# Another order for the pieces of a state-space scan and for the strips among attention scores

**Trace summary.** How to read it: one execution, slowest core, us unless ns; L and a number is a source line. 1 busy time by engine, 2 the same in 40 slices (tenths; PEclk the granted TensorE clock), 3 DMA queues, 4 the chain that set the end, 5 groups by cost and what they waited for, 6 DMA issues and landing times.

```text
span 284.4 us, 6539 instructions; the slowest of 8 cores (281.4 to 284.4 us)
## 1 busy us (share of the span) xinstructions
PE 229.9 (81%) x2512; PEld 144.1 (51%) x2512; DVE 218.8 (77%) x509; ACT 162.0 (57%) x293; POOL 72.4 (25%) x120
## 2 busy tenths in 40 slices
PE   1688697796968876774943899999999899999993
PEld 1465464473646455332400454434444438889993
DVE  2597791979999999799999778897888623568554
ACT  4437607459656964342200588898889694636210
POOL 9001727355773798500000120101010100000000
PEclk9997868699999999767575799999999999999999
DMA  5950006100000436112325750000000000000000
GB/s 107 247 118 5 2 6 137 41 9 7 7 0 6 108 102 173 26 43 57 95 75 128 254 195 0 2 3 1 2 2 2 0 2 0 0 2 2 21 0 18
DMA packets 26643, 14.28 MB, mean 50 GB/s; under 512 B 13332, under 2 KB 25236, under 8 KB 26228
## 3 DMA queue, kind: packets, MB, share of 16 engines
q1 hardware_dynamic: 26612, 13.86, 18.7%
HBM read 11.04 MB, written 3.60 MB: 51 GB/s over the span
## 4 chain that ended last, share of the span: by engine, by line
PE 40%; POOL 19%; issue 16%; DVE 16%; ACT 6%; DMA 1%; SPq 0%; POOLq 0%; DVEq 0%; ACTq 0%
PE bank L1509 9%; PE bank L1522 9%; DVE row_max L1681 9%; POOL x_pad L657 8%; POOL x_to L667 6%; PE bank L1492 5%; PE bank L1538 5%; DVE row_max L1685 4%; PE bank L1442 4%; POOL x_dt L650 2%; POOL x_ds L662 2%; PE bank L1005 1%; DMA w_modT<-in_wmod 1%; ACT seg_mix L1609 1%; PE bank L1450 1%
## 5 line engine op out<-in xcount | busy, mean ns | idle before, releaser
L1609 ACT ACTIVATE seg_mix<-bank 128x1024 f32<-128x1024 f32 x64 | 62.3, 1026 | 23.5 <-PE bank L1492 23.0
L1685 DVE TENSOR_REDUCE row_max<-bank 128x1 f32<-128x512 f32 (+1 forms) x72 | 46.1, 683 | 6.7 <-PE bank L1442 6.3
L1442 PE MATMUL bank<-k,q 64*128 64x512 bf16 (+1 forms) x160 | 34.5, 403 | 11.4 <-DVE row_max L1681 10.5
L1509 PE MATMUL bank<-seg_mix,v 128*32 128x256 f32 x512 | 34.3, 385 | 0.0
L1681 DVE TENSOR_REDUCE row_max<-bank 128x2 f32<-128x1024 f32 (+1 forms) x28 | 32.4, 1211 | 0.0
L1492 PE MATMUL bank<-q,k 64*128 64x256 bf16 x256 | 26.7, 277 | 0.8 <-ACT seg_mix L1609 0.7
L1636 POOL CAST max_rows<-neg_max 128x8 bf16<-128x8 f32 x8 | 1.7, 218 | 97.1 <-DVE neg_max L1693 97.1
L1743 DVE TENSOR_TENSOR seg_rhs<-seg_rhs,bank 128x512 f32<-128x512 f32 x16 | 11.0, 687 | 16.7 <-ACT seg_rhs L1594 15.3
L657 POOL TENSOR_TENSOR x_pad<-rows,dt 32x256 f32<-32x256 f32 x32 | 23.1, 721 | 2.0
L1594 ACT ACTIVATE seg_rhs<-bank 128x512 f32<-128x512 f32 x16 | 9.6, 597 | 23.5 <-PE bank L1522 23.4
L801 DVE SCALAR_TENSOR_TENSOR conv<-pre,conv_w,conv 128x256 f32<-128x256 f32 x48 | 22.1, 519 | 0.4 <-ACT conv L489 0.4
(11 more groups left out here) (204 smaller groups left out, 452.8 us busy)
## 6 DMA issues: line engine op xcount, KB each, us to landing
k<-k_stack SPq DMA_DIRECT2D x3, 512.0 KB, 4.7
q<-q_stack SPq DMA_DIRECT2D x4, 256.0 KB, 4.7
x_pad<-in_w_T SPq DMA_DIRECT2D x1, 1024.0 KB, 8.0
xc<-in_w_T SPq DMA_DIRECT2D x1, 1024.0 KB, 11.2
x_to<-in_w_T SPq DMA_DIRECT2D x1, 1024.0 KB, 13.2
seg_rhs<-in_neg_delta SPq DMA_DIRECT2D x4, 192.0 KB
k_stack<-qk_part SPq DMA_DIRECT2D x4, 192.0 KB, 2.1
x_all<-in_u_own SPq DMA_DIRECT2D x1, 512.0 KB, 6.0
```

The lines of the kernel that those rows point to most:

```text
L1442: last = MM(bank[:, bank_of[entry] + beside, i * (end - begin):(i + 1) * (end - begin)], q[half_rows(odd), pair, queries(of, slice(t * P, ...
L1509: last = MM(bank[32 * h:32 * h + 32, 6, 0:COLS], v_pad[:, kt, u % QUADS * HEADS + h, :], probs[:, n % RING, slot_of(h), :], start=(kt == 0 ...
L1609: A(probs[:, n % RING, :, :].rearrange("p h s -> p (h s)"), bank[:, 2 * (n % 2):2 * (n % 2) + 2, :].rearrange("p k s -> p (k s)"), ACT.Exp ...
L1685: V.tensor_reduce(row_max[:, of, r, t * HEADS + heads.start:t * HEADS + heads.stop:heads.step], frm.rearrange("p (h s) -> p h s", h=len(he ...
```

**Starting point.**

- time, 3 runs: 289.1 us median (288.56 to 301.13)
- the profiled execution: 286.26 us, span of its slowest core 284.4 us
- TensorE busy: 229.9 us (81%)
- VectorE busy: 218.8 us (77%)
- ScalarE busy: 162.0 us (57%)
- GpSimd busy: 72.4 us (25%)
- scale_state (L673) idle before it, ended by the use_state matmul L1075: 30.5 us in 8 times, longest 6.7 us
- a strip's maximum on VectorE, L1681: 1211 ns each, 28 times
- store of a part of k (k_stack), and load of k, to landing: 2.1 us, 4.7 us

**Task.**

```python
h = layernorm(x) * (1 + ca) + sa                  # x: 4 x 1024 x 128
zxbcdt = h @ in_proj_w.T
z, xBC, dt = split(zxbcdt)
dt = softplus(dt + dt_bias); A = -exp(A_log)
xBC = silu(causal_conv4(xBC) + conv_b); x_, B, C = split(xBC)
y = ssd_chunked(x_ * dt, A * dt, B, C, chunk=32)  # 32 heads of 8, state of 128
y = layernorm(y) * ln_w * silu(z)
x = x + ga * (y @ out_proj_w.T)
h = layernorm(x) * (1 + cb) + sb
h = h + attention(rmsnorm(h)) @ wo.T              # 16 heads of 8, softmax over 1024 keys
h = h + top2_of_8_experts(rmsnorm(h))
x = x + gb * h
```

**Change tried.** Every table of planned times has new values. No piece is added, dropped or given to another engine. The sorted order of GpSimd's pieces stays what it was; those of TensorE, VectorE and ScalarE change. Some that change on TensorE: `use_state(1)` stood behind `diagonal(0)(1)` and ahead of the x projection of the third turn, and now stands ahead of the first and behind the second. `use_state(2)` stood behind `turn_g(0)` and `project_out(0)`, and now stands ahead of both. The z projection of the last turn moves from ahead of `use_state(4)` to behind it. On VectorE, `second_rest(3)` stood behind 18 of the 24 early strips and stands behind 19.

```diff
-FILL_AT = (97.3, 99.6, 99.8, 100.7, 103.1, ...)
-READ_AT = (99.4, 100.7, 101.8, 102.9, 105.4, ...)
+FILL_AT = (104.9, 105.9, 107.5, 107.8, 109.9, ...)
+READ_AT = (106.3, 107.4, 109.1, 110.3, 111.4, ...)
...
-        {"xn": (5.0, 20.2, 34.0, 54.2),
-         "bc": (7.7, 23.8, 36.1, 55.5),
-         "cs": (11.2, 29.7, 45.1, 70.1),
-         "g": (49.7, 74.1, 89.4, 105.6),
-         "out": (51.5, 75.8, 92.3, 107.3),
+        {"xn": (8.0, 21.3, 40.4, 61.6),
+         "bc": (11.6, 29.4, 41.9, 66.1),
+         "cs": (19.0, 34.0, 50.8, 76.8),
+         "g": (57.9, 79.8, 96.5, 109.3),
+         "out": (59.5, 81.4, 98.0, 110.8),
...
-         "x": (12.1, 27.0, 41.4, 62.4),
-         "sums": (15.6, 30.1, 45.7, 68.7),
-         "z": (18.0, 33.0, 48.0, 71.0),
+         "x": (13.7, 31.4, 45.2, 67.8),
+         "sums": (19.5, 36.1, 51.3, 74.7),
+         "z": (22.1, 39.5, 54.1, 80.4),
...
-             ((4.4, 19.8, 31.0, 53.2), normalise_x),
+             ((6.6, 18.7, 24.3, 47.1), normalise_x),
...
-             ((10.0, 28.6, 41.2, 65.6), dt_last),
-             ((12.7, 33.1, 47.0, 72.7), split_sums),
+             ((17.2, 32.3, 49.5, 71.5), dt_last),
+             ((19.8, 39.1, 53.1, 78.8), split_sums),
...
-             ((68.2, 87.4, 104.8, 121.7), first_rest),
-             ((77.6, 89.0, 110.1, 124.6), second_rest),
-             ((24.9, 38.2, 54.8, 56.7, 76.3, 81.6, 84.1, 90.3), mix_heads(0)),
-             ((26.8, 42.5, 55.9, 61.1, 76.9, 82.2, 89.5, 94.5), mix_heads(1)),
-             ((36.4, 43.2, 57.4, 62.0, 79.3, 84.9, 91.0, 96.6), decay_y_off),
-             ((37.8, 46.5, 55.5, 66.7, 75.9, 83.7, 92.2, 98.0), add_state),
-             ((39.3, 45.7, 59.7, 64.8, 82.9, 86.2, 92.6, 98.4), add_y)],
+             ((74.2, 94.3, 108.5, 129.9), first_rest),
+             ((86.4, 96.2, 116.4, 131.6), second_rest),
+             ((30.1, 44.2, 58.5, 62.2, 80.6, 86.9, 89.4, 93.1), mix_heads(0)),
+             ((33.4, 47.6, 60.2, 65.6, 81.5, 87.5, 91.4, 98.8), mix_heads(1)),
+             ((40.9, 48.3, 63.1, 68.8, 84.6, 90.3, 96.7, 102.2), decay_y_off),
+             ((42.3, 50.7, 58.1, 67.7, 82.2, 89.1, 95.8, 105.2), add_state),
+             ((42.6, 51.0, 68.0, 74.8, 88.3, 92.3, 98.0, 104.1), add_y)],
...
-             ((20.7, 22.9, 37.3, 47.1, 57.8, 67.1, 78.4, 84.3), turn),
-             ((19.3, 26.6, 44.7, 51.1, 56.4, 77.3, 79.3, 86.7), difference(0)),
-             ((19.7, 27.9, 50.6, 54.6, 59.2, 77.9, 80.1, 91.9), difference(1)),
-             ((31.7, 40.1, 52.4, 59.6, 71.8, 80.6, 87.2, 95.6), use_state),
-             ((26.4, 39.8, 57.0, 61.1, 76.7, 83.4, 90.3, 93.3), diagonal(0)),
-             ((31.5, 43.3, 57.6, 62.2, 77.7, 83.7, 90.5, 95.3), diagonal(1)),
+             ((25.7, 34.5, 43.6, 53.0, 61.9, 69.3, 82.8, 90.1), turn),
+             ((25.1, 40.8, 50.2, 58.6, 63.7, 76.3, 84.4, 88.4), difference(0)),
+             ((27.4, 44.7, 55.1, 59.0, 74.1, 79.1, 87.9, 95.5), difference(1)),
+             ((37.8, 46.3, 55.6, 64.3, 77.3, 85.5, 93.3, 100.0), use_state),
+             ((33.3, 48.1, 60.5, 68.8, 82.4, 88.9, 95.1, 99.0), diagonal(0)),
+             ((35.7, 48.5, 61.2, 70.5, 84.9, 89.3, 96.1, 99.6), diagonal(1)),
```

More of the change, by code:

```diff
@@ L36 @@
 UNITS = HALVES * QUADS
[L38 to L41, removed]
+FILL_AT = (104.9, 105.9, 107.5, 107.8, 109.9, 111.8, 112.1, 112.7, 115.0, 116.1, 118.2, 119.9, 121.5, 122.1,
+           124.4, 124.8, 125.1, 126.3, 126.9, 128.0, 129.1, 130.3, 132.1, 133.8)
+READ_AT = (106.3, 107.4, 109.1, 110.3, 111.4, 113.7, 114.8, 116.9, 118.6, 119.7, 120.8, 122.0, 123.1, 124.2,
+           125.3, 126.5, 127.6, 128.7, 130.5, 132.0, 133.2, 134.3, 135.4, 136.6)
 AFTER_MAX = 3
@@ L117, in state_space_and_qkv @@
     USES_AT = (
-        {"xn": (5.0, 20.2, 34.0, 54.2),
-         "bc": (7.7, 23.8, 36.1, 55.5),
-         "cs": (11.2, 29.7, 45.1, 70.1),
-         "g": (49.7, 74.1, 89.4, 105.6),
-         "out": (51.5, 75.8, 92.3, 107.3),
-         "n2": (63.9, 83.9, 99.2, 115.0),
-         "qv": (66.1, 85.7, 102.4, 118.4)},
-        {"dt": (6.1, 22.1, 36.9, 57.2),
-         "x": (12.1, 27.0, 41.4, 62.4),
-         "sums": (15.6, 30.1, 45.7, 68.7),
-         "z": (18.0, 33.0, 48.0, 71.0),
-         "k": (66.7, 86.3, 102.0, 116.7)})
+        {"xn": (8.0, 21.3, 40.4, 61.6),
[3 more added lines that the diff above has]
+         "out": (59.5, 81.4, 98.0, 110.8),
+         "n2": (70.9, 89.7, 104.5, 120.9),
+         "qv": (72.1, 91.9, 106.2, 122.6)},
+        {"dt": (8.7, 28.3, 42.9, 63.1),
+         "x": (13.7, 31.4, 45.2, 67.8),
+         "sums": (19.5, 36.1, 51.3, 74.7),
+         "z": (22.1, 39.5, 54.1, 80.4),
+         "k": (72.9, 92.8, 107.0, 125.8)})
     number = [{(use, u): n for n, (_, use, u) in enumerate(sorted((at, use, u) for use, places in uses.items()
@@ L427, in load_qk @@
             sp.dma_start(keep["q"][:, :, of_q], q_pairs[:, :, of_q]).then_inc(q_loaded[v], 16)
[L429 to L432, removed]
+        run([((21.5, 41.0, 55.0, 80.7), build_segments),
+             ((43.0, -34.9, -1.9, 29.4), late_loads),
+             ((82.7, 93.9, 108.1, 126.9), store_qk),
+             ((87.1, 98.9, 119.1, 134.4), load_qk)])
     def scalar(act):
@@ L610, in second_part @@
             nc.scalar.copy(qk_part[:, 1, :], qk_rest[:]).then_inc(part1_ready, 1)
[L612 to L634, removed]
@@ new lines, in scalar @@
+        run([((8.9, 26.4, 40.6, 62.3), modulate),
+             ((15.7, -7.6, 25.4, 56.7), other_rstd),
+             ((12.4, -19.3, 13.7, 45.0), negate_A),
+             ((13.8, 32.0, 44.4, 68.3), copy_channels(0, 'bc', slice(2, 4))),
+             ((12.3, 30.2, 44.3, 65.2), softplus_exp),
+             ((16.3, 33.6, 49.4, 69.7), copy_channels(1, 'x', slice(0, 2))),
+             ((15.2, 31.3, 45.9, 68.1), softplus_ln),
+             ((21.5, 37.9, 53.2, 79.0), decay),
+             ((23.5, 41.5, 59.3, 81.6), silus),
+             ((53.6, 76.6, 94.4, 105.5), rstd_of_y),
+             ((55.4, 77.8, 95.4, 106.1), scale_y),
+             ((58.7, 80.6, 97.3, 110.1), copy_gT),
+             ((63.9, 84.0, 100.7, 113.8), rstd_of_x1),
+             ((65.8, 86.5, 102.4, 118.7), rms_of_h2),
+             ((67.4, 87.6, 103.5, 119.8), scale_h2),
+             ((71.2, 90.3, 105.0, 121.7), copy_n2T),
+             ((73.4, 93.2, 107.2, 124.5), first_part),
+             ((73.1, 93.0, 108.0, 126.8), copy_v),
+             ((81.1, 95.0, 114.3, 130.6), second_part),
+             ((27.7, 35.8, 46.5, 56.6, 62.8, 71.9, 84.5, 91.3), copy_rows),
+             ((25.9, 42.9, 50.9, 61.3, 66.9, 83.0, 85.8, 92.0), exponential(0)),
+             ((31.5, 46.0, 57.1, 61.8, 77.2, 83.5, 90.7, 97.8), exponential(1)),
+             ((36.4, 47.2, 65.4, 72.5, 85.2, 88.5, 96.4, 98.3), copy_y)])
@@ L675, in scale_state @@
                                ALU.mult).then_inc(state_scaled, 1)
-        run([((18.1, 33.5, 41.8, 54.1, 61.6, 73.6, 82.4, 89.8), inputs_of_tile),
-             ((32.8, 41.2, 53.5, 61.0, 73.0, 81.7, 89.2, 96.7), scale_state)])
+        run([((22.1, 40.0, 48.5, 57.8, 66.5, 79.6, 87.7, 95.5), inputs_of_tile),
+             ((39.3, 47.9, 57.2, 65.9, 79.0, 87.1, 94.9, 102.6), scale_state)])
     def vector(dve, early):
@@ new lines, in vector @@
+        run([((6.6, 18.7, 24.3, 47.1), normalise_x),
+             ((13.8, -15.1, 17.9, 49.2), other_means),
+             ((13.7, -41.3, -8.3, 23.0), widen_c),
+             ((23.7, 0.6, 33.6, 64.9), copy_gates),
+             ((10.2, 29.7, 43.7, 64.8), dt_raw),
+             ((12.6, 31.0, 45.2, 66.3), dt_sum),
+             ((17.2, 32.3, 49.5, 71.5), dt_last),
+             ((19.8, 39.1, 53.1, 78.8), split_sums),
+             ((15.6, 34.3, 46.4, 70.1), tap((2, 3), 0)),
+             ((16.4, 35.2, 51.8, 72.6), tap((2, 3), 1)),
+             ((17.9, 37.5, 55.6, 76.5), tap((2, 3), 2)),
+             ((21.4, 35.9, 56.4, 73.4), tap((0, 1), 0)),
+             ((22.1, 36.7, 57.2, 75.6), tap((0, 1), 1)),
+             ((22.9, 38.3, 59.1, 78.1), tap((0, 1), 2)),
+             ((28.5, 44.1, 64.7, 103.9), keep_halo),
+             ((24.8, 16.1, 49.1, 80.4), make_gates),
+             ((52.9, 76.4, 94.1, 105.0), mean_of_y),
+             ((54.9, 77.3, 94.9, 105.5), gate_y),
+             ((61.0, 82.6, 99.5, 112.5), add_output),
+             ((64.2, 83.8, 100.7, 115.9), gate_h2),
+             ((65.1, 85.9, 101.7, 118.0), shift_h2),
+             ((74.2, 94.3, 108.5, 129.9), first_rest),
[5 more added lines that the diff above has]
+             ((42.6, 51.0, 68.0, 74.8, 88.3, 92.3, 98.0, 104.1), add_y)],
@@ L1160, in tensor @@
              (USES_AT[1]["z"], project_z),
-             ((13.8, 10.6, 43.6, 74.9), spread_gates),
+             ((15.7, 10.6, 43.6, 74.9), spread_gates),
              (USES_AT[0]["g"], turn_g),
@@ L1166, in tensor @@
              (USES_AT[1]["k"], project_k),
-             ((20.7, 22.9, 37.3, 47.1, 57.8, 67.1, 78.4, 84.3), turn),
-             ((19.3, 26.6, 44.7, 51.1, 56.4, 77.3, 79.3, 86.7), difference(0)),
```

(14 more changed lines are left out.)

**Predicted.** The scan was taken as bound by the GpSimd–TensorE tile loop, with VectorE binding from 80 us. Gains of 4.2 us (tiles 1, 2, 4) less 1.1 us for late strips gave net 3.1 us: 286.0 us, range 280.5 to 291.0 us.

**Effect.** The kernel now needs 1.7% more time.

The changed kernel takes 294.47 us (median of 4 runs, 293.37 to 297.64), and its ratio to the kernel before is 1.017, with a 95% interval of 1.009 to 1.026. Executed again beside 13 executions of the kernel before, it takes 293.85 us against 286.89 us, a ratio of 1.020 (1.015 to 1.025). So the new order costs about 2%, some 5 to 7 us; forecast were 3 us less. In some executions the cores of one die run slower at a lower granted clock, two of the first four of the kernel before (301.13 and 302.96 us) and the first profiled one of the changed kernel among them; the ratios and typical spans leave these out, and the profile shown here is that of the second set.

What follows compares the result with a forecast made beforehand.

Steps and rivals of the forecast that it cites:

- GpSimd's loop through `use_state` bounds the scan: Scan, tile to tile: GpSimd makes inputs, TensorE's use_state follows, GpSimd scales the state; GpSimd idles 30.5 us before scaling.
- tile 1 gains 1.2 us: TensorE, tile 1: the diagonal (2.43 us wait, 0.58 us) moves behind use_state, the x projection (1.91 us) ahead; net 1.2 us.
- tile 2 gains 2.0 us: TensorE, tile 2: of 2.4 us from turn_g to use_state, about 0.4 us stays ahead, so 2.0 us are gained.
- tile 4 gains 1 us: TensorE, tile 4: the z projection leaves; 1 us estimated from the equal-sized x projection, halved for full clock.
- VectorE has room between 40 and 60 us and is full later: VectorE busy 12.00 of 20 us there, 19.59 of 20 us from 80 us on; gains only by filling early idle time.
- splitting the last q and k one strip later costs 1.1 us: Early strips: strips worth 1.2 us less cover the last part's store and load (2.1 and 4.7 us), returning about 1.1 us.
- the new places of the strips among the score steps are worth nothing: Attention scores: the reordering there was taken as zero, since no work is saved.
- The way named for a slower end: turn_g and project_out push output pieces into VectorE's full stretch, late keys leave waits: about 292 us; over 2% slower: 0.07.

**Why the prediction was wrong.**

**What made it slower.** The main cause is the order of TensorE's pieces in the second turn. `turn(1)` (transposes and products for tile 1) and `difference(0)` and `(1)` (its decays), which had been done ahead of the wait for VectorE's dta, were moved behind it. TensorE idled 2.18 us, its granted clock fell from 1.00 to 0.50, `turn(1)` and a diagonal stood in front of the sums, and sums and `use_state`, which the next tile waits for, ran at 1.2 GHz: the sums took 3.25 us on all eight cores. With these pieces alone put back, they took 1.67 us on all eight, tile 0's wait ahead of `scale_state` fell from 8.4 to 4.4 us (before: 5.4 us) and the median core's span from 289.9 to 284.8 us (before: 283.4 us). Two smaller causes add to it. In the first turn VectorE's means of later tiles wait for a load ahead of `dt_last(0)`, which makes dta; with the order of the first turn put back alone, the median core took 2.7 us less. And `dt_last(2)` is late; put back alone it brought the median core 3.3 us, the slowest 0.7 us. With all three put back together the kernel was at 0.997 (0.993 to 1.000) of the kernel before, and the loss was gone.

**That GpSimd's loop through `use_state` bounds the scan: right as the place where most of the loss shows, not as its source.** GpSimd's wait for `use_state` grew from 30.5 to 36.0 us on the profiled cores. What came late was upstream of it: VectorE's dta and TensorE's sums. The chain of work that ended last, traced back from the end, spends 19% of the span on GpSimd in the kernel before and 1% in the changed one. That share is weak evidence alone, since it is 2% in the kernel before with only the new strips, too. And 2.2 us were lost before the loop began, by the start of tile 0.

**That tile 1 gains 1.2 us, by a diagonal and its wait that move behind `use_state(1)`: right, and somewhat small.** Its wait fell from 5.2 to 3.6 us. (The rows used, 2.43 + 0.58 - 1.91 us, give 1.1 us and not 1.2.)

**That tile 2 gains 2.0 us, because `turn_g` and `project_out` move behind `use_state(2)`, and tile 4 gains 1 us: wrong.** This step failed. It counted the pieces taken from in front of `use_state` and took for granted that the ones left there would start when they did. The wait of tile 2 rose from 5.1 to 9.4 us: the diagonal that had stood in front of `use_state(1)`, and its wait for VectorE, now stood in front of the sums and of `use_state(2)`, `dt_last(2)` came later, and the sums took 3.09 us instead of 1.72 us. With `dt_last(2)` alone put back the wait was 5.7 us; with all three places put back it was 8.0 us, so how these three share the rise stays open. A wait that is moved behind one deadline stands in front of the next one. Tile 4's wait went from 6.6 to 7.0 us.

**What was left out: the first two turns.** The sum held no term for the new order up to `use_state(0)`. There lay 4.8 us of the loss: 2.2 us at the start of tile 0 and 2.6 us by the start of tile 1. The sum put it at nothing without a reason, though the moves stood in the diff, `dt_last(0)` behind the means and the taps, `turn(1)` behind the projections.

**That the clock stays as it is: an assumption never spoken of.** All costs were taken from rows at the clock of before. TensorE's busy time for the same matmuls grew from 229.9 to 241.1 us on the profiled cores.

**That VectorE has room between 40 and 60 us and is full later: half right.** The 12.00 of 20 us of the early stretch were read on the slowest core, whose granted clock was low there (0.71). On the other seven cores of the same execution VectorE was busy 15.3 to 16.9 us; between 80 and 100 us it was busy 19.0 us or more on six of the eight, 16.7 and 17.5 us on two. One core was no measure of the room.

**That splitting the last q and k one strip later costs 1.1 us: too large.** From the last add to the first exponential the median core takes 40.1 us instead of 39.7 us, so 0.4 us. **That the new places of the strips among the score steps are worth nothing: nearly.** Put alone into the kernel before they bring 0.4% (ratio 0.996, 0.992 to 0.999).

**The way named for a slower end** (output pieces pushed into VectorE's full stretch, about 292 us) came near the time, but by luck: 8.0 us of loss were there by tile 3, at 72 us, ahead of that stretch.

**What to carry to other kernels.**

When an order of work is changed, follow each wait that is moved to the next piece that somebody waits for; look above all at the pieces that used to fill the time in which an engine waits, and at what stands behind a load. On TensorE a stretch without such filling can cost twice: by the work that now stands behind the wait, and by the half clock for what follows, here 1.6 us of displaced work and 2.35 us of clock on one path. In a program on eight cores read such stretches on all of them: the slowest core sets the time, and a repair that helps the median core by 3.3 us moved the slowest by 0.7 us.

**What was not expected of the hardware.**

A wait of 2.18 us on TensorE, with 0.82 us busy in 3 us around it, was followed by a fall of the granted clock from 1.00 to 0.50 for at least 7 us, in which TensorE was busy without a pause (39 to 46 us). With the same order of this stretch a wait of 1.4 to 1.6 us did the same (order of the first turn put back, sums in 3.25 us on all eight cores), while two of the 24 profiled cores with that order waited 2.2 us and ran the sums in 1.77 and 2.01 us. And the cores of one execution, which compute the same shapes in the same order, differ: in the changed kernel's executions the slowest core takes 3.7 to 7.0 us more than the fastest, in those of the kernel before 2.3 to 5.9 us, with granted clocks from 0.84 to 0.89 and from 0.90 to 0.92 in the profiled ones.
